# Identity, bias rows and row selector in one array and one transfer behind W1

**Trace summary.** How to read it: one execution, slowest core, us unless ns; L and a number is a source line. 1 busy time by engine, 2 the same in 40 slices (tenths; PEclk the granted TensorE clock), 3 DMA queues, 4 the chain that set the end, 5 groups by cost and what they waited for, 6 DMA issues and landing times.

```text
span 107.1 us, 1650 instructions; the slowest of 8 cores (105.0 to 107.1 us)
## 1 busy us (share of the span) xinstructions
PE 93.3 (87%) x480; PEld 76.5 (71%) x480; DVE 80.3 (75%) x232; ACT 65.0 (61%) x212; POOL 71.0 (66%) x52
## 2 busy tenths in 40 slices
PE   4998198665698999995999998999999999999791
PEld 3775186454477788865898876889868888888690
DVE  3004699595998597999999995699998999794111
ACT  4003346386489396698855989974299786783120
POOL 0777749409978998998798385775904949994000
PEclk9999859999999999999999999999999999999999
DMA  1686199800000000000000039000000000000000
GB/s 28 118 251 187 15 240 231 307 8 0 6 6 6 3 3 3 3 0 3 9 0 0 6 71 338 1 0 6 0 6 0 0 0 0 0 0 0 0 6 0
DMA packets 3389, 4.99 MB, mean 47 GB/s; under 512 B 1123, under 2 KB 2211, under 8 KB 3380
## 3 DMA queue, kind: packets, MB, share of 16 engines
q1 hardware_dynamic: 2740, 4.72, 15.9%
q0 software_dynamic: 640, 0.17, 1.6%
HBM read 4.88 MB, written 0.00 MB: 46 GB/s over the span
## 4 chain that ended last, share of the span: by engine, by line
PE 45%; DVE 16%; DMA 10%; ACT 10%; POOL 9%; issue 7%; DVEq 0%
DMA gathered<-table,row_idx 8%; ACT scaled L684 7%; PE y_banks_S L516 6%; PE y_banks_V L516 5%; PE y_banks_S L521 5%; PE y_banks_S L517 5%; PE y_banks_V L517 5%; PE y_banks_V L521 5%; POOL w_lo L291 5%; POOL gathered L363 4%; PE x_bank L466 4%; DVE prod L752 3%; DVE sums L841 3%; DVE pair_lo L769 3%; PE x_bank L559 2%
## 5 line engine op out<-in xcount | busy, mean ns | idle before, releaser
L684 ACT ACTIVATE scaled<-y_banks_S,x 128x128 f32<-128x128 f32 x168 | 46.5, 426 | 10.9 <-PE y_banks_S L521 9.9
L841 DVE SCALAR_TENSOR_TENSOR sums<-y_banks_V,x,sums 128x128 f32<-128x128 f32 x125 | 34.5, 343 | 1.3 <-PE y_banks_V L521 1.2
L363 POOL DMA_INDIRECT gathered<-table,row_idx x20 | 21.3, 1065 | 5.3 <-issue 4.4
L387 POOL TENSOR_TENSOR pool_sum<-scaled 128x1024 f32<-128x1024 f32 (+1 forms) x8 | 18.1, 2264 | 8.9 <-ACT scaled L684 8.6
L516 PE MATMUL y_banks_S<-w_hi,x_hi 128*128 128x512 f32 (+1 forms) x43 | 17.8, 413 | 0.6 <-ACT scaled L684 0.6
L517 PE MATMUL y_banks_S<-w_lo,x_hi 128*128 128x512 f32 (+1 forms) x43 | 16.9, 394 | 0.0
L521 PE MATMUL y_banks_S<-w_hi,x_lo 128*128 128x512 f32 (+1 forms) x43 | 16.9, 393 | 0.0
L387 POOL TENSOR_TENSOR pool_sum<-pool_sum,scaled 128x512 f32<-128x512 f32 (+1 forms) x8 | 13.7, 1707 | 3.9 <-ACT scaled L684 3.2
L516 PE MATMUL y_banks_V<-w_hi,x_hi 128*128 128x512 f32 (+1 forms) x37 | 15.2, 412 | 0.9 <-DVE sums L841 0.9
L517 PE MATMUL y_banks_V<-w_lo,x_hi 128*128 128x512 f32 (+1 forms) x37 | 14.2, 384 | 0.0
L521 PE MATMUL y_banks_V<-w_hi,x_lo 128*128 128x512 f32 (+1 forms) x37 | 14.2, 384 | 0.0
(11 more groups left out here) (73 smaller groups left out, 128.7 us busy)
## 6 DMA issues: line engine op xcount, KB each, us to landing
w_f<-w_t SPq DMA_DIRECT2D x4, 512.0 KB, 7.1
wt<-w_top SPq DMA_DIRECT2D x2, 512.0 KB
w_sum<-w_a SPq DMA_DIRECT2D x1, 448.0 KB
w_other<-w_b SPq DMA_DIRECT2D x1, 448.0 KB
w_f<-w_t SPq DMA_DIRECT2D x1, 448.0 KB
gathered<-table,row_idx POOLq DMA_INDIRECT x20, 3.9
ident_f<-ident SPq DMA_DIRECT2D x1, 64.0 KB, 3.4
b_rows<-b SPq DMA_DIRECT2D x1, 64.0 KB
```

The lines of the kernel that those rows point to most:

```text
L363: nc.gpsimd.indirect_dma_start(out=gathered[:, n, :], out_offset=None, in_=table, in_offset=bass.IndirectOffsetOnAxis(ap=row_idx[:, n:n + ...
L387: nc.gpsimd.tensor_tensor(to, one, other, ALU.add).then_inc(pool_step, 1)
L684: last = nc.scalar.activation(to[:, f * S:(f + 1) * S], y_bank["S"][n % RING["S"]][:, f * S:(f + 1) * S], ACT.Copy, scale=x0[:, t, first + ...
L841: nc.vector.scalar_tensor_tensor(out=acc, in0=y, scalar=x, in1=b2_rows[:] if start else acc, op0=ALU.mult, op1=ALU.add).then_inc(acc_done, 1)
```

**Old kernel.**

| | before |
|---|---|
| time, median of 3 runs | 109.64 us (109.19 to 111.14) |
| profiled execution, its own time | 108.9 us |
| its span, slowest core / all cores | 107.1 us / 105.0 to 107.1 us |
| PE, DVE, ACT, POOL busy | 87%, 75%, 61%, 66% of the span |
| chain that ended last, by engine | PE 45%, DVE 16%, DMA 10%, ACT 10%, POOL 9%, issue 7% |
| q1 (loads of SyncE) | 2740 packets, 4.72 MB |
| q0 (gathers of GpSimd) | 640 packets, 0.17 MB |
| SyncE's issues begin at | indices 0.74, identity 1.20, W1 1.66 and 2.13, selector 2.60, bias rows 3.08, W2's first chunk 3.55 us |

**Computes.**

```python
def _cin_layer(x0, xk, W, b):
    out = jnp.einsum('bhd,bmd,shm->bsd', xk, x0, W) + b[None, :, None]
    return jax.nn.relu(out)
e = jnp.stack([tbl_0[ids[:, 0]], ..., tbl_38[ids[:, 38]]], axis=1)   # 512 x 39 x 16
x1 = _cin_layer(e, e, W1, b1)                                        # W1: 128 x 39 x 39
x2 = _cin_layer(e, x1, W2, b2)                                       # W2: 128 x 128 x 39
z = jnp.concatenate([x1.sum(axis=-1), x2.sum(axis=-1)], axis=-1)     # 512 x 256
h = jnp.concatenate([z, dense_ctx], axis=1)
h = jnp.maximum(h @ W_top1 + b_top1, 0.0)
h = jnp.maximum(h @ W_top2 + b_top2, 0.0)
y = h @ W_top3
```

**Change tried.** The identity (128 x 128), the bias rows (b2, repeated on the host for all 128 partitions) and the selector (128 x 8) become one array `consts` of 128 x 264 floats, loaded in one transfer that is issued behind the two of W1 and before the first chunk of W2. In SBUF the three names are slices of one tile. The first transposes now wait for this transfer, and VectorE waits for the same one ahead of the bias rows. TensorE's own wait for the selector is gone. Nothing else changes.

```diff
-        ident_f = sb("ident_f", [P, P])
-        sel = sb("sel", [P, TILE_ROWS])
+        consts_sb = sb("consts_sb", [P, P + S + TILE_ROWS])
+        ident_f = consts_sb[:, 0:P]
+        b2_rows = consts_sb[:, P:P + S]
+        sel = consts_sb[:, P + S:P + S + TILE_ROWS]
...
-        b2_rows = sb("b2_rows", [P, S])
...
             sp.dma_start(idx_in[:], idx).then_inc(idx_loaded, 16)
-            sp.dma_start(ident_f[:], ident).then_inc(ident_in, 16)
             sp.dma_start(w1_sum[:], w1_a).then_inc(w1_in, 16)
             sp.dma_start(w1_other[:], w1_b).then_inc(w1_in, 16)
-            sp.dma_start(sel[:], sel_rows).then_inc(sel_in, 16)
-            sp.dma_start(b2_rows[:], b2.rearrange("(a s) -> a s", a=1).broadcast_to([P, S])).then_inc(bias_in, 16)
+            sp.dma_start(consts_sb[:], consts).then_inc(consts_in, 16)
             for c in range(W2_CHUNKS):
                 if c == HELD_FROM:
...
             warm_up(WARM_UP)
-            pe.wait_ge(ident_in, 16)
+            pe.wait_ge(consts_in, 16)
             turn(0, 0)
...
-            pe.wait_ge(sel_in, 16)
             for t in range(TILES):
                 tile(t)
...
             split_x1(0)
-            dve.wait_ge(bias_in, 16)
+            dve.wait_ge(consts_in, 16)
...
-    dram("b2", np.asarray(inputs["L0_rec_b2"]))
-    dram("ident", np.eye(P, dtype=np.float32))
-    dram("sel_rows", sel_rows)
+    b2_rows = np.broadcast_to(np.asarray(inputs["L0_rec_b2"]), (P, S))
+    dram("consts", np.concatenate([np.eye(P, dtype=np.float32), b2_rows, sel_rows], axis=1))
```

More of the change, by code:

```diff
@@ L126, in after, with build @@
         engine.wait_ge(semaphore, value)
-def build(nc, idx, table, ctx_t, w1_a, w1_b, w2_t, b2, ident, sel_rows,
+def build(nc, idx, table, ctx_t, w1_a, w1_b, w2_t, consts,
           w_top1, b_top1, w_top2, b_top2, w_top3, out):
@@ L233, in build @@
         idx_loaded = sem("idx_loaded")
-        sel_in = sem("sel_in")
-        ident_in = sem("ident_in")
+        consts_in = sem("consts_in")
         w1_in = sem("w1_in")
         w2_in = [sem(f"w2_in{c}") for c in range(W2_CHUNKS)]
-        bias_in = sem("bias_in")
         top_in = sem("top_in")
@@ L436, in turn @@
                     last = nc.tensor.transpose(bank[:, i * P:(i + 1) * P], prod[t % 2][:, c * P:(c + 1) * P],
-                                               ident_f[:])
+                                               ident_f)
                 last.then_inc(turned, 1)
@@ L558, in sum_last @@
                         pe.wait_ge(pool_step, pool_until(TILES))
-                    last = nc.tensor.matmul(last_bank, block, ident_f[:], start=(i == 0), stop=(i == len(blocks) - 1))
+                    last = nc.tensor.matmul(last_bank, block, ident_f, start=(i == 0), stop=(i == len(blocks) - 1))
                 last.then_inc(x2_full, 1)
@@ L840, in tile @@
                             start = own_step == 0
-                            nc.vector.scalar_tensor_tensor(out=acc, in0=y, scalar=x, in1=b2_rows[:] if start else acc,
+                            nc.vector.scalar_tensor_tensor(out=acc, in0=y, scalar=x, in1=b2_rows if start else acc,
                                                            op0=ALU.mult, op1=ALU.add).then_inc(acc_done, 1)
```

**Outcome.** The edit cost 2.2% of the run time.

| | before | after |
|---|---|---|
| time, median | 110.01 us (109.19 to 111.14, 4 runs) | 112.25 us (111.75 to 114.16, 4 runs) |
| ratio after / before | | 1.0223, 95% interval 1.0164 to 1.0282 |
| profiled execution, its own time | 108.9 us | 114.16 us |
| its span, slowest core / all cores | 107.1 us / 105.0 to 107.1 us | 112.4 us / 105.9 to 112.4 us |
| q1 (loads of SyncE) | 2740 packets, 4.72 MB | 2452 packets, 4.72 MB |

The kernel became slower by 2.2%. Ratios and their intervals compare only executions outside a slower state that the chip shows at times, while medians take in every execution. The profiled execution after is the slowest of its four, so its size isn't used against the median. Which cores are long changes with the execution: the slowest were cores 4 (112.4 us, profiled), 4 (110.1 us), 7 (109.9 us) and 6 (110.9 us).

The account below looks back on a forecast made before the run. The prediction took the first 21 us to be bound by incoming data, with VectorE waiting for small gathers. Sum: 109.64 us less about 0.4, with nothing changed behind 21 us, so 109.2 us, from 108.3 to 110.2.

Parts of the forecast that it names:

- The identity may land later: First transposes: they wait for VectorE's products until 13.04 us, so the identity may land some 8 us later than now.
- W1's own arrival is worth nothing: W1's sum on VectorE: W1, issued at about 1.20 instead of 1.66 us, gains nothing; VectorE waits for the gathers behind it.
- The drain comes 0.3 to 0.6 us sooner: First loads in SyncE's queue: their drain, and with it the gathers' landing, comes 0.3 to 0.6 us earlier.
- The six issues: SyncE, index load to W2's first chunk: two of six issues, about 0.47 us apart, go; that chunk at about 2.6 us.
- W2's held chunks then start as much earlier, so the tile 2 wait moves with it: Held W2 chunks: they start 0.3 to 0.6 us earlier, and VectorE's 1.05 us wait for tile 2's rows moves too.
- The way to slower: Held W2 chunks released before tile 1's last gather is served; VectorE's transpose slips some 4 us: 112.7 us; slower by over 2%: 0.06.

**Why the prediction was wrong.**

The prediction was 109.2 us, from 108.3 to 110.2 us, a gain of 0.4 us.

**The main cause.** The change made the first loads drain about a microsecond sooner, and in this kernel that is a loss. Tile 0's rows release 2 MB of held W2 chunks; after the change they do so on some cores before the last gather of tile 1 has been served, and that gather then takes 7.81 us from issue to landing on core 4, and VectorE idles for 6.21 us. The three cores with waits of 5.09, 5.78 and 6.21 us are the three longest (110.2, 111.2 and 112.4 us; the others 105.9 to 107.3 us). The time is that of the slowest core, so a few unlucky cores of eight are enough: 112.25 us against 110.01 us, ratio 1.0223 (1.0164 to 1.0282). Four runs show the cause: with the held chunks released only behind tile 1's rows no core waited over 0.53 us for them and the median was 110.59 us (109.81 us for the kernel before, measured with it); with the selector and bias rows moved behind W2, and nothing merged, the kernel before lost as much (ratio 1.0250, 1.0141 to 1.0358); with 68 KB of useless loads added to the changed kernel the ratio fell to 1.0026 (0.9971 to 1.0081), though the median of all its runs stayed at 110.44 us, against 109.40 us; and the identity alone behind W1 left the time as it was (1.0006, 0.9978 to 1.0035).

**The identity may land later: held.** The prediction said that the first transposes wait for VectorE's products and not for the identity. They still did after the change (core 4: at 12.26 us, released by the products; the merged array, issued at 2.13 us, had landed 6.7 us later, at about 8.8 us).

**W1's own arrival is worth nothing: held for the chain, but not for GpSimd.** VectorE's sum of W1 moved earlier, from 8.62 us to 7.85 us in the mean of the start, and was followed by idle time as before. But it runs beside the gathers that GpSimd is still issuing, and an issue beside it can take up to 1.85 us instead of 0.94 us. The six instructions up to tile 1's last gather took 6.16 us in the mean, against 6.02 us before, and the first of them began at 3.26 us against 3.14 us. Together that is 0.26 us.

**The drain comes 0.3 to 0.6 us sooner: mis-sized.** VectorE's first transpose of gathered rows moved from 11.18 to 10.16 us in the mean of eight cores, 1.02 us. The use of tile 0's rows moved from 11.64 to 10.64 us. The forecast had the right sign, and about half the size. The six issues that it counted between the index load and W2's first chunk are five; the two that the change takes away are right, and W2's first chunk was issued at 2.60 us as forecast.

**"W2's held chunks then start as much earlier, so the tile 2 wait moves with it": the step that failed.** The prediction carried the earlier arrival of tile 0's rows straight through to the end as a gain of 0.4 us. The held chunks do start earlier, but GpSimd's gathers don't: they follow each other at their own pace, and the instruction that issues tile 1's last one ended at 10.60 us in the mean before and at 10.86 us after. Between it and the use of tile 0's rows lay 1.03 us on the mean core before, and as little as 0.65 us on the core whose rows the prediction was worked from. A use 1.00 us earlier and an issue 0.26 us later leave -0.22 us. One core of the kernel before was already over the edge (-0.15 us, wait of 1.08 us); a look at that core would have shown that the reserve was smaller than the gain being forecast. On the four cores that escaped this wait, tile 2's rows were used at 19.07 to 20.15 us behind waits of 0.58 to 1.90 us (before, one core in eight waited, 1.05 us): the tile 2 wait did not move forward with the release but grew, and the spans of these cores stayed what they were (106.25 us in the mean, against 106.2 us).

**Which cores are struck is set mostly by the issue.** On the three long cores tile 0's rows were used at 10.50 to 11.11 us, no earlier than on the four that escaped (10.57 to 10.91 us). What was late there was the start of tile 1's last gather: 10.32 to 11.14 us, against 9.16 to 9.62 us. (A fourth core waited 2.31 us with an ordinary issue, at 9.41 us, and an early use of tile 0's rows, at 9.97 us; its span was 107.3 us.) On core 4 it moved from 9.53 to 11.14 us, 0.71 us by a later index load and 0.90 us by one long issue beside VectorE's sum, while the use of tile 0's rows moved by 1.13 us. The earlier release takes most of the reserve, and the scatter of the issue decides for the most part which cores pay.

**The way to slower was named, at 112.7 us, and given a chance of 0.06.** It was that the held chunks are released before tile 1's last gather has been served. That mechanism is what happened. That its 112.7 us lies close to the median of 112.25 us is partly luck: it added 3 us to the slowest core (a slip of 4 us, 1 us of it regained), while the three long cores became 3.2, 5.2 and 5.8 us longer, and core 4 regained nothing of its slip of 5.05 us. The error of the forecast was to weigh this way without subtracting: the issue of the gather and the arrival that releases W2 were both in the trace of the kernel before, and their distance was never set against the expected shift, nor looked at on the other seven cores, though the slowest core sets the time.

**How a small gather can cost 6 us.** On core 4 of the changed kernel the DMA engines are 95% busy from 16 to 20 us with W2, at 298 GB/s, while TensorE, ScalarE and GpSimd do nothing and VectorE works 0.92 us. The wait has a second price: TensorE's granted clock, which had fallen to 0.50 near 13 us in both kernels, was back by the stretch from 16 to 20 us before (0.98) and is still 0.50 there after, so that the 19 matmuls of the first layer, with their waits, fill 4.73 us, from 22.00 to 26.73 us (before 3.10 us, from 17.80 to 20.90 us). The clock follows the wait and isn't its cause: on core 7 of the kernel with selector and bias rows behind W2 it was 1.00 until 16 us, when the wait had already run for 3.5 us. The Trainium skill, "TensorE: Matmul & The Clock Gate", Part 1, describes two levels for this clock, half and full, set by how busy the engine has been; the trace agrees, with 0.50 kept through the idle stretch and 0.98 where the engine worked.

The Trainium skill, "DMA: Bandwidth & Descriptors", section "Queues, rings and completion order", has each DMA engine take turns between the queues that have work, a whole packet at a time. By that rule alone a small gather in a queue of its own should not have to wait for most of 2 MB; here it took 7.81 us from issue to landing with W2 queued, and the measurement decides. The packets in the trace of core 4 show where the time goes. From 12.63 to 16.18 us no packet of any gather starts, while 201 packets of 4 KB of W2 do (0.82 MB); the sixth batch of 16 packets in the queue of the gathers, which is this gather's, starts between 16.18 and 18.23 us. Why it is served so late is not settled by these runs.

**Open.** How much of the 1.0 us comes from the two issues saved, and how much from fewer small packets (2740 to 2452) or from bias rows that are no longer read 128 times from one row of memory, was not separated. That the later release on the changed kernel left it at 110.59 us goes with a new wait of 2.8 us for tile 2's rows on its two longest cores; a release that also protects tile 2 was not tried.

**What to carry to other kernels.**

When an arrival releases a large transfer, a change that brings the arrival forward must be checked against what is still to be issued by engines that don't get faster: subtract the two times, on every core, and compare the reserve with the expected shift. A release that must come behind certain small transfers should wait for those transfers, and not for something that merely used to come late enough. The same gathers can be protected for one tile and still be caught in the next, so look at the next wait of the same kind.

**What the runs showed of the hardware.**

A load of 20 KB at the head of the queue does not land at a fixed time: GpSimd waited for it 2.05 to 2.43 us on the cores before, 2.00 to 2.90 us after, and 3.24 us on one core of the kernel with selector and bias rows behind W2, where the same identity transfer followed it as before.

GpSimd's issue of a gather usually took 0.94 us, but 1.85 us where VectorE's sum of two W1 arrays ran beside it (core 4 after, at 7.74 us; the sum ran from 7.67 us for 1.09 us), which delayed the gathers behind it. The Trainium skill, "GPSIMD Engine Reference", section 8, says that GpSimd shares its SBUF interfaces with VectorE and contends with instructions that have two SBUF inputs; the trace agrees for this pair, 1.85 us against 0.94 us.
